# Spectral mixer after a window attention: filters kept once, signal spectra in two variants, contiguous coefficients, a round's loads in two parts

**Trace summary.** The page is one execution under the profiler, slowest core; times in us unless marked ns, Lnnn a source line. Parts: engine busy times, 40 slices in busy tenths (PEclk is TensorE's granted clock), DMA queues, the critical chain, the costliest instruction groups (busy, mean ns, idle before and its releaser), DMA issues. The chain is left out here.

```text
span 4809.4 us, 162661 instructions
## 1 busy us (share of the span) xinstructions
PE 3586.2 (75%) x52286; PEld 2589.5 (54%) x52286; DVE 2391.0 (50%) x3981; ACT 2266.9 (47%) x5101; POOL 1265.3 (26%) x4160
## 2 busy tenths in 40 slices
PE   4337688677777777877887788778893798998965
PEld 1125455455555555554554555455661487887855
DVE  2155475466556545754764575466562533333322
ACT  1025466555555555655555565556781232333310
POOL 1013243234334333433343243234441000000000
PEclk9998898888888888888888898888996799999987
DMA  2314333333443343344334334333326645345469
GB/s 79 106 54 106 101 89 97 97 97 85 102 102 93 89 100 96 87 103 104 91 87 105 95 94 95 97 97 88 61 42 96 224 86 103 79 97 101 79 138 291
DMA packets 800004, 485.09 MB, mean 101 GB/s; under 512 B 550265, under 2 KB 779002, under 8 KB 791962
## 3 DMA queue, kind: packets, MB, share of 16 engines
q1 hardware_dynamic: 739874, 408.07, 36.8%
q10 hardware_dynamic: 59360, 67.44, 4.8%
HBM read 264.58 MB, written 209.19 MB: 99 GB/s over the span
## 5 line engine op out<-in xcount | busy, mean ns | idle before, releaser
L556 POOL COPY Ksel<-Kexp 96x128 int32 x3136 | 927.9, 338 | 1780.2 <-PE ps L1184 1626.7
L919 DVE TENSOR_REDUCE Mx<-ps 128x2 f32<-128x512 f32 x1568 | 1058.0, 686 | 502.0 <-PE ps L1162 495.5
L768 ACT ACTIVATE Pr<-ps 128x1024 f32<-128x1024 f32 x784 | 800.9, 1022 | 977.3 <-PE ps L1184 826.9
L1182 PE MATMUL ps<-Qbd,Ksel 96*128 96x128 bf16 x6272 | 896.6, 232 | 22.3 <-issue 21.0
L1184 PE MATMUL ps<-MT,each 84*128 84x128 bf16 x6272 | 896.9, 232 | 1.2 <-issue 1.0
L689 ACT ACTIVATE Vsel<-Vpx 64x72 f32 x3136 | 815.3, 260 | 135.2 <-DMA Vpx<-v_dram 65.9
L1162 PE MATMUL ps<-Ksel,Qbd 96*128 96x256 bf16 x3136 | 643.9, 289 | 143.1 <-POOL Ksel L556 93.8
L1182 PEld LDWEIGHTS ps<-Qbd,Ksel 96*128 96x128 bf16 x6272 | 658.9, 105 | 109.3 <-issue 100.1
L1184 PEld LDWEIGHTS ps<-MT,each 84*128 84x128 bf16 x6272 | 659.8, 105 | 101.8 <-issue 94.0
L1201 PE MATMUL ps<-Pr,Vsel 128*9 128x64 f32 x25088 | 532.3, 228 | 117.5 <-ACT Vsel L689 64.3
L1201 PEld LDWEIGHTS ps<-Pr,Vsel 128*9 128x9 f32 x25088 | 387.4, 94 | 310.5 <-issue 309.9
(11 more groups left out here) (168 smaller groups left out, 3653.0 us busy)
## 6 DMA issues: line engine op xcount, KB each, us to landing
q_dram<-Pq SPq DMA_DIRECT2D x336, 112.0 KB
k_dram<-Pk SPq DMA_DIRECT2D x336, 112.0 KB
Kexp<-k_dram ACTq DMA_DIRECT2D x112, 336.0 KB, 4.3
Qbd<-q_dram SPq DMA_DIRECT2D x224, 168.0 KB, 4.2
Vpx<-v_dram ACTq DMA_DIRECT2D x112, 252.0 KB
s_dram<-S SPq DMA_DIRECT2D x8, 2048.0 KB, 13.1
Sin<-s_dram SPq DMA_DIRECT2D x64, 256.0 KB, 4.7
z_dram<-Zs SPq DMA_DIRECT2D x128, 128.0 KB, 3.7
```

What stands on the lines that cost most here:

```text
L556: nc.gpsimd.tensor_copy(dst[:, w, :, k, :], src[:, :, bass.ds(win[k] * (PX // 2), PX // 2)])\
L768: nc.scalar.activation(Pr[k][:].rearrange("q c p h x -> q (c p h x)"), ps[:, ST0 + 2 * k:ST0 + 2 * k + 2, :].rearrange("q a b -> q (a b)") ...
L919: nc.vector.tensor_reduce(Mx[u % 2][:, 2 * half:2 * half + 2, w], ps[:, half, :].rearrange("q (p k) -> q p k", p=2), AX.X, ALU.max).then_i ...
L1182: mm(out, Ksel[u % 2][:, w, p, 2 * c:2 * c + 2, :].rearrange("r k x -> r (k x)"), query(u, w, p), start=True, stop=False)
```

**Old kernel.**

| what | before |
|---|---|
| time, median of 3 runs | 4814.14 us (4807.32 to 4816.4) |
| the profiled execution: time | 4811.22 us |
| the profiled execution: span | 4809.4 us |
| TensorE matmul, weight load busy | 75%, 54% of the span |
| VectorE, ScalarE, GpSimd busy | 50%, 47%, 26% |
| mean granted TensorE clock | 0.876 of full |
| attention | 0 to 3641 us |
| preparation, rounds, end of the mixer | 3641 to 3809, to 4659, to 4809 us |

**Computes.**

```python
t = t + ffn(layer_norm(t))
# ffn, for the one branch i that the gumbel weights pick (T, T/2, T/4 or T/8 tokens):
Vf = rfft(phi, n=4096)                       # 16 filters
U_plus  = irfft(Vf * rfft(u),       n=4096)
U_minus = irfft(Vf * rfft(u * sgn), n=4096) * sgn
out = einsum('btkd,k,kde->bte', U_plus,  sigma ** 0.25, M_phi_plus[i]) \
    + einsum('btkd,k,kde->bte', U_minus, sigma ** 0.25, M_phi_minus[i]) \
    + sum_j einsum('btd,de->bte', shift(u, j), M_u[i][j])          # j = 0, 1, 2
```

**Modification.** The variants change sides. Before, `Vh` and so `Gs` held every filter product in two variants (256 columns for two k), and a signal spectrum came once. Now `Vh` holds real and imaginary part once (128 columns), and `Uh` holds the signal spectrum in two variants, so that Z has 32 weights (16 images, two variants) and 64 columns. `Mbd` is laid out with e first, so that the 128 weights of one e lie side by side; `choose` writes it with a step of 512 bytes. `Fw` is split into `Fw` for the signal and `Fv` for the filters; `load_sf` (two `Sf`, one `Fv`) is issued early in the round before, and TensorE waits for it at the start of a round and for the rest (`load_in`) only ahead of the signal spectra. `raw` has memory of its own. The rows of `inv` and the layout of `z_dram` follow on the host and in the DMAs. The core of the diff, in the order of the file (coefficients; SP's loads, stores and step; the copies of G; TensorE's step):

```diff
-                    dst = Mbd[rows, h].rearrange("p d e -> p (d e)")
+                    dst = Mbd[rows, :, h, :].rearrange("p e d -> p d e")
...
+                def load_sf(p):
...
                         sp.dma_start(Sf[half], sp_dram[r].rearrange("a c k -> c a k")[:, bass.ds(p * 2, 2), :])\
-                            .then_inc(in_loaded, 16)
+                            .then_inc(sf_loaded, 16)
-                    sp.dma_start(Fw[:], fwd[:, bass.ds(p * 2, 2), :]).then_inc(in_loaded, 16)
+                    sp.dma_start(Fv[:], fwd[:, bass.ds(p * 2, 2), 4 * NB:6 * NB]).then_inc(sf_loaded, 16)
...
-                                         Zs[k][32 * q:32 * q + n_img].rearrange("b j x -> b (j x)")).then_inc(z_stored[k], 16)
+                                         Zs[k][32 * q:32 * q + 2 * n_img].rearrange("b j x -> b (j x)")).then_inc(z_stored[k], 16)
...
                 def step(p, last):
+                    if not last:
+                        hold(sp, "sp", v_mm, p + 1)
+                        load_sf(p + 1)
                     store_inverse(p - 1)
                     load_inverse(p)
                     if not last:
-                        hold(sp, "sp", uh_mm, p * 4 + 4)
+                        hold(sp, "sp", uh_mm, p * 8 + 8)
                         load_in(p + 1)
                     turn(p)
...
-                for n in range(odd, 32, 2):
+                for n in range(odd, 16, 2):
-                    copy(Gs[:, :, :, :, 2 * n:2 * n + 2].rearrange("p a r b e -> p (a r) b e"),
-                         ps[:, n % 4, :].rearrange("p (e x b) -> p x b e", e=2, b=NB)).then_inc(s, 1)
+                    copy(Gs[:, :, :, 4 * n:4 * n + 4].rearrange("p a b e -> p (a b) e"),
+                         ps[:, n % 4, :].rearrange("p (e x) -> p x e", e=4)).then_inc(s, 1)
...
                 def step(p, first):
-                    hold(pe, "pe", in_loaded, p * 112 + 112)
+                    hold(pe, "pe", sf_loaded, p * 48 + 48)
...
-                    for n in range(32):
+                    for n in range(16):
-                        for e in range(2):
-                            last = mm(ps[:, n % 4, 256 * e:256 * e + 256],
-                                      Mbd[:, :, :, 2 * n + e].rearrange("k h d -> k (h d)"),
+                        for e in range(4):
+                            last = mm(ps[:, n % 4, 128 * e:128 * e + 128],
+                                      Mbd[:, 4 * n + e].rearrange("k h d -> k (h d)"),
                                       Vh[:].rearrange("k a x -> k (a x)"), start=True, stop=True)
...
+                    hold(pe, "pe", in_loaded, p * 80 + 80)
+                    for n in range(8):
+                        k, bank = n // 4, n % 4
+                        if k == 1:
+                            hold(pe, "pe", uh_dve if n % 2 else uh_act, p * 4 + (bank // 2 + 1))
+                        for b in range(4 * bank, 4 * bank + 4):
+                            col = (b % 4) * 128
+                            mm(ps[0:C, bank, col:col + 128], Sin[:, k, b * C:b * C + C], Fw[:, k, 0:2 * NB],
+                               start=True, stop=True)
+                            last = mm(ps[C:2 * C, bank, col:col + 128], Sin[:, k, b * C:b * C + C], Fw[:, k, 2 * NB:4 * NB],
+                                      start=True, stop=True)
...
-                        for jj in range(4):
+                        for jj in range(2):
-                            for j in range(4):
+                            for j in range(8):
                                 for q in range(4):
-                                    last = mm(ps[32 * q:32 * q + n_img, Z_BANK + t % 2, 128 * j:128 * j + 128],
-                                              Uh[k][:, :, be], Gs[:, k, :, be, :], start=True, stop=True)
+                                    last = mm(ps[32 * q:32 * q + 2 * n_img, Z_BANK + t % 2, C * j:C * j + C],
+                                              Uh[k][:, :, :, be].rearrange("p b v -> p (b v)"), Gs[:, k, be, :],
+                                              start=True, stop=True)
```

More of the change, by code:

```diff
@@ L1628, in mixer @@
             Sin = tensor(ctx, "Sin", [128, 2, COLS])
-            Uh = [tensor(ctx, f"Uh{k}", [128, n_img, NB]) for k in range(2)]
-            Vh = tensor(ctx, "Vh", [128, 2, 2 * NB])
-            Zs = [tensor(ctx, f"Zs{k}", [128, 4, 4 * 2 * C]) for k in range(2)]
+            Gs = tensor(ctx, "Gs", [128, 2, NB, C])
+            Uh = [tensor(ctx, f"Uh{k}", [128, n_img, 2, NB]) for k in range(2)]
+            Vh = tensor(ctx, "Vh", [128, 2, NB])
+            Zs = [tensor(ctx, f"Zs{k}", [128, 2, 8 * C]) for k in range(2)]
             Zr = [tensor(ctx, f"Zr{k}", [128, n_img, C]) for k in range(2)]
@@ L1669, in load_in @@
                                 .then_inc(in_loaded, 16)
+                    sp.dma_start(Fw[:], fwd[:, bass.ds(p * 2, 2), 0:4 * NB]).then_inc(in_loaded, 16)
+                def load_sf(p):
+                    for r in range(2):
+                        half = slice(NB * r, NB * r + NB)
                         sp.dma_start(Sf[half], sp_dram[r].rearrange("a c k -> c a k")[:, bass.ds(p * 2, 2), :])\
-                            .then_inc(in_loaded, 16)
-                    sp.dma_start(Fw[:], fwd[:, bass.ds(p * 2, 2), :]).then_inc(in_loaded, 16)
+                            .then_inc(sf_loaded, 16)
+                    sp.dma_start(Fv[:], fwd[:, bass.ds(p * 2, 2), 4 * NB:6 * NB]).then_inc(sf_loaded, 16)
                 def load_inverse(p):
@@ L1743, in copy_z @@
                         hold(eng, name, z_stored[1], p * 64 + 16)
-                    hold(eng, name, z_mm, p * 8 + (t + 2))
-                    copy(Zs[t // 4][:, t % 4, :], ps[:, Z_BANK + odd, :]).then_inc(s, 1)
+                    hold(eng, name, z_mm, p * 4 + (t + 2))
+                    copy(Zs[t // 2][:, t % 2, :], ps[:, Z_BANK + odd, :]).then_inc(s, 1)
             def copy_inverse(eng, name, copy, s, odd, p):
@@ L1819, in step @@
                     for k in range(2):
[L1820 to L1821 removed]
+                        mm(ps[0:KAP, I_BANK, NB * k:NB * k + NB], Sf[:, k, :], Fv[:, k, 0:NB], start=True, stop=True)
+                        last = mm(ps[C:C + KAP, I_BANK, NB * k:NB * k + NB], Sf[:, k, :], Fv[:, k, NB:2 * NB],
                                   start=True, stop=True)
@@ L1833, in step @@
                         inverse(p - 1)
-                    hold(pe, "pe", g_act, p * 16 + 18)
-                    hold(pe, "pe", g_dve, p * 16 + 18)
-                    for k in range(2):
[L1838 to L1845, removed]
@@ L1846, in step @@
-                    for k in range(2):
-                        hold(pe, "pe", uh_act, p * 2 + (k + 1))
-                        hold(pe, "pe", uh_dve, p * 2 + (k + 1))
-                        for jj in range(4):
-                            t = 4 * k + jj
-                            hold(pe, "pe", z_dve if t % 2 else z_act, p * 4 + (t // 2 + 1))
-                            for j in range(4):
+                    hold(pe, "pe", g_act, p * 8 + 10)
+                    hold(pe, "pe", g_dve, p * 8 + 10)
@@ new lines, in step @@
+                    hold(pe, "pe", in_loaded, p * 80 + 80)
[9 more added lines that the diff above has]
+                                      start=True, stop=True)
+                        last.then_inc(uh_mm, 1)
@@ L1984, in dft_mats @@
     outmask = inside.transpose(1, 2, 0).reshape(-1)
-    return [np.ascontiguousarray(m, np.float32) for m in (dft, fwd, inv.reshape(2 * NB, AL, 2 * NB), idft, inmask, outmask)]
+    return [np.ascontiguousarray(m, np.float32) for m in (dft, fwd, inv.reshape(4, 16, 2, AL, 2 * NB).transpose(0, 2, 1, 3, 4).reshape(2 * NB, AL, 2 * NB), idft, inmask, outmask)]
 def const_mats():
```

57 lines of the change are left out of this document (32 added, 25 removed).

**After the run.** Faster: a run takes 5.8% less time than it did.

The changed kernel takes 4537.83 us, median of 4 runs (4528.9 to 4539.51); the kernel before took 4815.27 beside it, median of 4 (4807.32 to 4817.01). The ratio is 0.9418, 95% interval 0.9405 to 0.9431. The profiled executions took 4528.9 and 4811.2 us, with the same mean granted clock, 0.876.

A forecast was written before the change was run, and what follows sets the result against it. TensorE's own chain plus a 2.7 us wait for loads bounds each round, with G held by columns and strided loads at once. Sum: 4811 - 319 (rounds) + 20 (coefficients) = 4512 us; range 4470 to 4615.

The forecast's parts named there:

- G at 111 ns: Coefficient products: 128 records with 128 columns and dense weights at 111 ns each, 14.2 us a round instead of 30.3.
- Rival 5: G: float32 loads of 128 weights stay at 219 ns, only clock is saved; 224 us more, 4736 us, chance 4%.
- rival 1: TensorE: weight loads don't run under matmuls, so the round stays 51.3 us; slower, 4831 us, chance 3%.
- Signal spectra and Z: TensorE's round: signal spectra grow to 7.2 us, 3.3 more; Z falls from 8.3 to 4.1 us.
- Rival 4: Z: strided loads of its four groups share one stream; Z 14.1 us, 160 more, 4672 us, chance 8%.
- The wait for loads: Round's start: it waits only for Sf and Fv, issued in the round before, so the 2.7 us wait goes.
- rival 2: Rounds: the clock still falls once a round, through the 1 us pause; 45 us more, 4557 us, chance 11%.
- Zr: Loads ahead of the inverse: about 18 us until landed, TensorE arrives after 19.8; margin some 4 us.
- rival 3: Rounds: Zr is late and becomes the bound, each round losing 3 us; 4557 us, chance 11%.
- the first round's cold start and its wait for loads offset each other: Start of the rounds: these two effects were taken to cancel within the -319 us for the rounds.
- 8 x 4096 elements at 1.74 ns, 57 us: Preparation, VectorE: eight coefficient instructions writing transposed take 57 us instead of 31.6, 25 more.
- Rival 6: Preparation: read and write of the coefficients take turns, +60 instead of +20 us; 4552 us, chance 9%.

The follow-up runs named there:

- the two half changes: Changed kernel with the old coefficient layout: 4727.63 us, ratio 0.9809; kernel before with the new coefficient layout alone: 4845.49 us, ratio 1.0053.
- the loads issued together: Changed kernel with all loads of a round issued after the signal spectra and awaited at the round's start: 4690.56 us, ratio 0.9744.
- the dense accumulation: Changed kernel with three coefficient branches added up in raw, only the last instruction writing transposed Mbd: 4494.3 us, ratio 0.939.

**Why the prediction was right, point by point.**

The prediction was 4512 us; the median is 4537.83, the profiled execution 4528.9. Against the profile 16.7 us are missing, and the stages hold them: rounds 7.0, preparation 7.9, attention 3.4, end -1.6. The median lies 9 us above the profiled execution, as the one of before lies 4 above its own; within one kernel the stage that varies is the attention.

**G at 111 ns: right**, in pace and in mechanism. 111 ns and a load of 192 were taken from L1943 and measured; 14.4 us for 14.2. That two limits of the same price held G was read from the earlier trace rows, and the two half changes show each limit alone: 221 ns with strided loads, 485.9 us as before with 256 columns. Rival 5 (loads stay at 219 ns) is out. So is rival 1, that loads don't run under matmuls: L1841 has 192 ns of load and 275 of matmul in a record every 111. The Trainium skill (TensorE: Matmul & The Clock Gate, "The mechanism") says in its list of what overlaps that a load overlaps a running matmul only in another row group; L1841 uses all 128 rows, and its 111 ns don't agree with that. The same section also lets a load run ahead when it goes to a background weight buffer, which the 111 ns would allow; no run here shows whether that is what happens.

**Signal spectra and Z**: 7.1 us for 7.2, and 4.4 for 4.1. A group of four takes 64 to 66 ns for the 60 that were taken. Rival 4 (one stream of loads, 14.1 us) is out: 16 ns lie between the starts of loads that last 143.

**The wait for loads: right**, it is gone, and left in it would have cost 8.4 us a round instead of the 2.7 of the earlier trace rows, as the loads issued together show.

**The clock: right.** Each steady round pauses for 0.9 us ahead of G and 0.4 behind Z and stays at 1.00, so rival 2 is out there; in this profile only the first and the third round have a cold stretch (below). The loads together show its condition: with 8 us of nothing the clock is at 0.54 behind.

**Zr: right.** SP's timeline across the end of a round answers to the earlier trace rows, and the landings to the earlier trace rows:

```profile
4100.15 3.42 SPq L1668 DMA_DIRECT2D Sin<-s_dram  x4
...
4105.69 6.13 SPq L1699 DMA_DIRECT2D z_dram<-Zs  x8
4112.23 2.14 SPq L1706 DMA_DIRECT2D Zr<-z_dram  x2
```

```profile
z_dram<-Zs SPq DMA_DIRECT2D x104, 128.0 KB, 2.5
Zr<-z_dram SPq DMA_DIRECT2D x26, 512.0 KB, 5.0
```

The first Zr load is issued 12.1 us after the first Sin load, not 10.5: without the two Sf issues the first Zs store still goes out 5.5 us after the first Sin load, 6.4 before, so 0.8 us went and not 2.2. The second is issued at 4113.9 and lands at 4119.0, and TensorE wants it at 4122.3: a margin of 3.3 us for the 4 forecast. The landing stayed at 5.0 us (4.9 before) with DMA engines at 0.74 (0.76 forecast), so rival 3 is out.

**The rounds: -312 for -319.** By the starts of L1820 and L1833 in each round:

| part of the stage | before | after | difference | by the prediction's terms |
|---|---|---|---|---|
| ahead of the first matmul | 11.5 | 5.3 | -6.2 | 0 |
| first three rounds | 153.6 | 102.1 | -51.5 | -60.6 |
| twelve rounds | 615.5 | 379.5 | -236.0 | -242.4 |
| last round to the end | 70.4 | 52.1 | -18.3 | -16.5 |

A steady round is 0.5 us longer than forecast: 0.2 each in G and at the start, 0.3 in Z, -0.1 in the signal spectra. The first three rounds are the larger miss, 9.1 us. The step "the first round's cold start and its wait for loads offset each other" held, and better than forecast: the first round with what lies ahead of it gave 23.3 us for 20.2. What failed is that the sum took the second and third rounds for steady ones: they gave 34.4 us (104.6 to 70.1) of 40.4. Windows of the three rounds, then of the start of G in the third:

```profile
3844.30:3876.30 32.00, 29.21 (x522) 28.38 (x523) 9.29 (x14) 8.64 (x15) 0.00 (x0) 0.90 0.44 74
3876.00:3912.00 36.00, 30.86 (x541) 27.13 (x533) 11.43 (x18) 9.83 (x17) 0.00 (x0) 1.00 0.71 141
3912.00:3946.40 34.40, 32.97 (x528) 29.62 (x529) 11.49 (x18) 9.84 (x17) 0.00 (x0) 0.90 0.60 127
...
3913.00:3922.00 9.00, 8.50 (x53) 8.54 (x54) 1.71 (x4) 1.85 (x4) 0.00 (x0) 0.68 0.85 197
```

TensorE has 2.2 us without work late in the second round's Z, for which the profile names no wait, and at the start of the third round's G the clock is 0.68. The pause stood in the waits of the kernel before, in the same place. Before, then after:

```profile
PE mps L1855 <- issue: 2.4, 1, 2.4
```

```profile
PE mps L1871 <- issue: 2.2, 1, 2.2
```

There it cost little, because the wait for Fw behind it shrank to 1.2 us from the usual 2.7, and because every round began at the lower clock in any case, as in the earlier trace rows; with the wait gone and the clock at 1.00, it now costs its own length and a cold start. The second round also has 1.3 us without work early in G. In all three profiles of the changed kernel the second and third rounds take 34.3 to 39.9 us and no later one does.

What TensorE lacks in these pauses was not tried. The trace points at the loading of instructions. The queue that carries them, in the second round and then in the thirteen later ones of the waits above:

```profile
q8 instruction: 5, 0.08, 1.2%
...
q8 instruction: 1, 0.02, 0.0%
```

In each of these three profiles and in the one of before, the pause in Z ends 1.4 to 1.5 us after a packet of that queue has ended. That is a coincidence in time, seen four times, and not a proof: the cause stays open.

**The preparation: mis-sized, +27.9 for +20.** Where and why was right: the transposed write on VectorE, in front of copies that TensorE waits for. Three sizes were off, two of them in "8 x 4096 elements at 1.74 ns, 57 us", which measured 61.5. The six L1574 took 8.96 us each and not 7.1, 11.0 more in all: the strided write costs 0.70 ns an element (2.88 us for 4096), near the copy's 0.65, but the strided read of the sum so far, which L1544 was taken to excuse, costs 0.39 more. The two L1572 took 3.8 us each and not 7.1, 6.6 less in all: the sum gave them L1576's 1.09 ns an element where the earlier trace rows have 0.57 (2350 ns for 4096), and their strided write adds 1.47 us, half of what it adds to the form with two inputs. So 61.5 lies near 57 in part by luck. The third is "some 5 us come back", which measured 2: VectorE rose by 29.9, the stage by 27.9. The U loads did get ahead, and TensorE's wait for them fell by 6.6 us (59.0 to 52.4), but its waits for VectorE's copies rose by 32.6 (0.4 to 33.0), more than VectorE's own work. Rival 6 (read and write take turns, 14.3 us an instruction) measured 8.96, so it is out in size. The Trainium skill (SBUF — State Buffer, "Door 1: The DMA port swizzle") asks two accesses to the same 16-byte line for full rate. The three prices of the dense accumulation agree that a strided write and a strided read both cost, but together they make 8.96 us, twice the dense instruction, and not the 14.3 us of turns, which were an addition of the prediction's own.

**What to carry to other kernels.**

Where two limits of one engine have the same price (here 256 columns and 128 strided weights, 220 ns both), an edit that cuts one of them shows nothing and may read as useless: cut both before judging either. A wait behind a chain grows as the chain is shortened, so price a load's early issue in the new round (153 us here) and not in the old one (2.7 us a round). When a layout must be transposed, do it in one step of a sum and keep the other steps dense, and look at what stands behind that engine in its queue.

**What the runs showed beside this.**

- The same VectorE instruction of 35 x 4096 elements takes 4.47 us dense, 7.35 with single floats written 512 bytes apart, and 8.96 with one input read like that too; the one-input form goes from 2.35 to 3.83.
- Dense 32-weight loads take 110 ns instead of 143, and four of them with their matmuls 61 instead of 65 ns: a quarter less load buys 6% of pace.
- The untouched attention differs by up to 39 us between profiled executions (3624.1 to 3663.5), more than several of the edits are worth.
